# A scatter that waits only for tiles of lower experts, by counts computed on the chip

### What is the reference?

```python
scores = jax.nn.sigmoid(x @ router_w.T)
_, topk_idx = jax.lax.top_k(scores + e_bias[None, :], TOP_K)
topk_w = jnp.take_along_axis(scores, topk_idx, axis=1)
topk_w = topk_w / (topk_w.sum(axis=-1, keepdims=True) + 1e-20)
combine = jnp.zeros((T, E), x.dtype).at[jnp.arange(T)[:, None], topk_idx].add(topk_w)

def step(acc, xs):
    gu_w, d_w, c = xs
    g, u = jnp.split(x @ gu_w.T, 2, axis=1)
    y = jax.nn.silu(g) * u @ d_w.T
    return (acc + c[:, None] * y, None)
```

### Which lines change?

`place_tiles` also computes, for each tile, how many even and how many odd tiles have an expert with a lower number, in units of 16, the count that one scatter adds to its semaphore, and at least 16. The one semaphore of the scatters becomes two, for even and odd tiles. From the third tile on GpSimd loads both counts into a register before a scatter and waits for them; the second tile waits for the first. ScalarE writes into a buffer `y` once the scatter of the tile two before it has landed. Unused tiles get spare entries and spare rows of `out` of their own, 16 times 128 instead of 128.

```diff
--- before.py
+++ after.py
@@ -40,6 +40,7 @@
 STEP = N_TILES0 // (UNITS - UNITS0)
 SPACING = 6
 SKIPPED = 1 << 20
+UNUSED1 = N_TILES1 - T * K1 // P
 
 
 C_ID, C_UP, C_IOTA, C_TOK, C_START = 0, 128, 256, 320, 336
@@ -76,6 +77,7 @@
         self.ones = self.sb(ctx, "ones", [P, P], BF16)
         self.tile_expert = self.sb(ctx, "tile_expert", [P, N_TILES1], I32)
         self.tile_begin = self.sb(ctx, "tile_begin", [P, N_TILES1], I32)
+        self.tile_after = self.sb(ctx, "tile_after", [P, 2, N_TILES1], I32)
         self.ident = self.const[:, C_ID:C_ID + P]
 
     def sb(self, ctx, name, shape, dt=F32):
@@ -932,6 +934,8 @@
         after = sb("after", [P, N_TILES1, E])
         te = sb("te", [P, N_TILES1])
         begin = sb("begin", [P, N_TILES1])
+        first = sb("first", [P, N_TILES1])
+        first_i = sb("first_i", [P, N_TILES1], I32)
 
         router_in = pg.sem("r1_router_in")
         dve = pg.sem("r1_dve")
@@ -1216,11 +1220,20 @@
 
                     link(nc.vector.tensor_tensor(after[:], after[:], all_ends, ALU.mult))
                     link(nc.vector.tensor_reduce(begin[:], after[:], AX.X, ALU.max))
+                    for i in range(2):
+
+                        link(nc.vector.tensor_scalar(first[:], begin[:], float((1 - i) * P), None, ALU.add))
+                        link(nc.vector.tensor_copy(first_i[:], first[:]))
+                        link(nc.vector.tensor_scalar(first_i[:], first_i[:], 8, 4, ALU.logical_shift_right,
+                                                     ALU.logical_shift_left))
+                        link(nc.vector.tensor_copy(first[:], first_i[:]))
+                        link(nc.vector.tensor_scalar(first[:], first[:], 16.0, None, ALU.max))
+                        link(nc.vector.tensor_copy(pg.tile_after[:, i, :], first[:]))
                     link(nc.vector.tensor_tensor(begin[:], start, begin[:], ALU.subtract))
                     link(nc.vector.scalar_tensor_tensor(out=begin[:], in0=te[:], scalar=float(T), in1=begin[:],
                                                         op0=ALU.mult, op1=ALU.add))
 
-                    link(nc.vector.tensor_scalar(begin[:], begin[:], float(E * T), None, ALU.min))
+                    link(nc.vector.tensor_scalar(begin[:], begin[:], float(E * T + (UNUSED1 - 1) * P), None, ALU.min))
                     link(nc.vector.tensor_scalar(te[:], te[:], float(E - 1), None, ALU.min))
                     nc.vector.tensor_copy(pg.tile_begin[:], begin[:])
                     nc.vector.tensor_copy(pg.tile_expert[:], te[:])
@@ -1581,7 +1594,7 @@
         entries_in = [pg.sem(f"{name}entries_in{i}") for i in range(LISTS)]
         rows_in = [pg.sem(f"{name}rows_in{i}") for i in range(ROWS)]
         cleared = pg.sem(name + "cleared")
-        added = pg.sem(name + "added")
+        added = [pg.sem(f"{name}added{i}") for i in range(2)]
         row_turned = pg.sem(name + "row_turned")
         xT_ready = pg.sem(name + "xT_ready")
         gated = pg.sem(name + "gated")
@@ -1591,6 +1604,7 @@
         hT_ready = pg.sem(name + "hT_ready")
         downed = pg.sem(name + "downed")
         y_ready = pg.sem(name + "y_ready")
+        waited = pg.sem(name + "waited")
 
         def entries_landed(eng, j):
             eng.wait_ge(entries_in[j % LISTS], 16 * (j // LISTS + 1))
@@ -1601,7 +1615,7 @@
                 def load_entries(j):
                     if j >= LISTS:
                         entries_landed(sp, j - LISTS)
-                    begin = sp.value_load(pg.tile_begin[0:1, j:j + 1], min_val=0, max_val=E1 * T)
+                    begin = sp.value_load(pg.tile_begin[0:1, j:j + 1], min_val=0, max_val=E1 * T + (UNUSED1 - 1) * P)
                     sp.dma_start(entries[:, j, :], dram["list1"][bass.ds(begin, P), :]
                                  ).then_inc(entries_in[j % LISTS], 16)
 
@@ -1624,12 +1638,18 @@
                         bounds_check=T - 1, oob_is_err=False).then_inc(rows_in[j % ROWS], 16)
 
                 def add(j):
+
+                    if j == 1:
+                        pool.wait_ge(added[0], 16)
+                    for i in range(2 if j >= 2 else 0):
+                        n_before = pool.value_load(pg.tile_after[0:1, i, j:j + 1], min_val=16, max_val=8 * n_tiles)
+                        pool.wait_ge(added[i], n_before)
+                        pool.sem_inc(waited, 1)
                     pool.wait_ge(y_ready, j + 1)
-                    if j:
-                        pool.wait_ge(added, 16 * j)
                     nc.gpsimd.indirect_dma_start(
                         out=total, out_offset=bass.IndirectOffsetOnAxis(ap=entries[:, j, 0:1], axis=0),
-                        in_=y[j % 2], in_offset=None, bounds_check=T + P - 1, compute_op=ALU.add).then_inc(added, 16)
+                        in_=y[j % 2], in_offset=None, bounds_check=T + UNUSED1 * P - 1,
+                        compute_op=ALU.add).then_inc(added[j % 2], 16)
 
 
                 for i in range(ROWS):
@@ -1643,7 +1663,8 @@
                     add(j)
                     if j + ROWS == n_tiles:
                         gather(n_tiles - 1)
-                pool.wait_ge(added, 16 * n_tiles)
+                for i in range(2):
+                    pool.wait_ge(added[i], 8 * n_tiles)
 
             @block.tensor
             def _(pe):
@@ -1721,7 +1742,7 @@
                 def store(j):
                     act.wait_ge(downed, j + 1)
                     if j >= 2:
-                        act.wait_ge(added, 16 * (j - 1))
+                        act.wait_ge(added[j % 2], 16 * (j // 2))
                     nc.scalar.activation(y[j % 2], bank[6 + j % 2][:], ACT.Copy,
                                          scale=entries[:, j, 1:2].bitcast(F32)).then_inc(y_ready, 1)
 
@@ -2214,7 +2235,7 @@
         "beta": np.broadcast_to(a["L1_xattn_gn_beta"].reshape(1, D), (P, D)),
         "decay": decay_table(),
         "unused0": unused_slots(np.arange(N_TILES0 * P) // N_TILES0),
-        "unused1": unused_slots(np.arange(E1 * T + P) % P),
+        "unused1": unused_slots(np.concatenate([np.arange(E1 * T) % P, np.arange(UNUSED1 * P)])),
     }
     nc = bacc.Bacc("TRN2", target_bir_lowering=False, num_devices=1)
     dram, sent = {}, {}
@@ -2224,11 +2245,11 @@
         dram[name] = nc.dram_tensor(f"in_{name}", v.shape, mybir.dt.from_np(v.dtype), kind="ExternalInput").ap()
     dram["rows"] = nc.dram_tensor("rows", (T, D), F32).ap()
     dram["turned_rows"] = nc.dram_tensor("turned_rows", (UNITS, P, KC, UNIT), F32).ap()
-    for layer, slots in ((0, N_TILES0 * P), (1, E1 * T + P)):
+    for layer, slots in ((0, N_TILES0 * P), (1, E1 * T + UNUSED1 * P)):
         dram[f"list{layer}"] = nc.dram_tensor(f"list{layer}", (slots, 2), I32).ap()
     for e in range(2):
         dram[f"total0_{e}"] = nc.dram_tensor(f"total0_{e}", (T + P, D), F32).ap()
-    dram["out"] = nc.dram_tensor("out", (T + P, D), F32, kind="ExternalOutput").ap()
+    dram["out"] = nc.dram_tensor("out", (T + UNUSED1 * P, D), F32, kind="ExternalOutput").ap()
     build(nc, dram)
     r = run_bass_kernel_spmd(nc, [sent], core_ids=[0])
     return np.asarray(r.results[0]["out"])[:T].reshape(B, S, D)
```

### What did one profiled run look like?

One profiled execution on the slowest core, in us unless ns is written; L12 is line 12 of the kernel. 1 busy time (PEld: TensorE's weight loads), 2 busy tenths in 40 slices (PEclk: granted clock), 3 DMA queues, 4 the chain that ended last, 5 costly groups with the idle time before them and its releaser, 6 DMA issues. The chain is left out here.

```text
span 1702.9 us, 18485 instructions
## 1 busy us (share of the span) xinstructions
PE 1358.9 (80%) x5753; PEld 805.8 (47%) x5753; DVE 522.1 (31%) x1354; ACT 406.8 (24%) x691; POOL 662.8 (39%) x621
## 2 busy tenths in 40 slices
PE   0138999599999999962899897888398998999895
PEld 0016676254554545522455676665144454444452
DVE  7885773011111111107101665465011111111110
ACT  3532321011111111103443111331022232222221
POOL 0560577233333333325310432167134444444442
PEclk9968999799999999985899998899699999999998
DMA  9106410299999999937130002741745554444442
GB/s 369 62 0 232 165 63 1 87 338 367 367 386 364 380 359 375 373 101 296 43 111 0 13 1 77 316 77 44 185 72 86 90 91 90 79 88 88 91 59 39
DMA packets 91386, 273.52 MB, mean 161 GB/s; under 512 B 27020, under 2 KB 29836, under 8 KB 77728
## 3 DMA queue, kind: packets, MB, share of 16 engines
q1 hardware_dynamic: 60592, 217.89, 34.7%
q0 software_dynamic: 30720, 54.69, 17.2%
HBM read 224.16 MB, written 52.89 MB: 163 GB/s over the span
## 5 line engine op out<-in xcount | busy, mean ns | idle before, releaser
L1630 POOL DMA_INDIRECT out<-x_res,e_entries x80 | 126.0, 1575 | 257.8 <-DMA out<-x_res,e_entries 179.0
L1667 PE MATMUL bank<-e_gate_up,x_res 128*128 x640 | 223.4, 493 | 0.8 <-ACT x_res L1713 0.8
L1687 PE MATMUL bank<-e_down,x_res 96*128 x320 | 154.3, 605 | 17.2 <-DMA e_down<-in_down 16.6
L1449 PE MATMUL bank<-e_gate_up,e_xT 128*64 128x352 f32 x1024 | 159.8, 464 | 0.7 <-ACT e_xT L1491 0.7
L1404 POOL DMA_INDIRECT total<-e_y,e_targets x64 | 91.9, 1435 | 172.6 <-ACT e_y L1500 158.7
L503 PE MATMUL bank<-r_xnT,s_gate_up 128*128 128x256 f32 (+2 forms) x640 | 149.5, 392 | 3.9 <-DVE x_res L535 3.9
L1667 PEld LDWEIGHTS bank<-e_gate_up,x_res 128*128 128x128 f32 x640 | 116.8, 193 | 66.6 <-issue 4.2
L503 PEld LDWEIGHTS bank<-r_xnT,s_gate_up 128*128 128x128 f32 (+2 forms) x640 | 113.6, 180 | 35.6 <-issue 8.7
L512 PE MATMUL bank<-s_down,s_hT 128*128 128x512 f32 (+2 forms) x256 | 122.0, 618 | 10.2 <-DVE s_hT L530 10.2
L628 POOL DMA_INDIRECT list<-r_entries,r_slots x96 | 94.6, 986 | 82.1 <-DVE r_entries L851 53.7
L1449 PEld LDWEIGHTS bank<-e_gate_up,e_xT 128*64 128x64 f32 x1024 | 80.0, 138 | 83.0 <-issue 59.4
(11 more groups left out here) (272 smaller groups left out, 1900.8 us busy)
## 6 DMA issues: line engine op xcount, KB each, us to landing
e_gate_up<-in_gate_up SPq DMA_DIRECT2D x64, 1408.0 KB, 9.6
e_down<-in_down SPq DMA_DIRECT2D x32, 1024.0 KB, 13.0
e_down_rest<-in_down_rest SPq DMA_DIRECT2D x32, 384.0 KB, 14.8
e_gate_up<-in_gate_up SPq DMA_DIRECT2D x16, 768.0 KB, 17.3
total<-xa_zeros SPq DMA_DIRECT2D x32, 256.0 KB, 4.1
rows<-r_normed SPq DMA_DIRECT2D x32, 256.0 KB, 3.9
e_down<-in_down SPq DMA_DIRECT2D x16, 384.0 KB, 15.0
x_res<-in_x SPq DMA_DIRECT2D x4, 1024.0 KB, 9.0
```

What stands on the lines that cost most here:

```text
L1449: last = nc.tensor.matmul(bank[half][r, 0:W], xT[:, k, r], gate_up[:, i, e, k, half * W:(half + 1) * W], start=(k == 0), stop=(k == KC - 1))
L1630: nc.gpsimd.indirect_dma_start(out=total, out_offset=bass.IndirectOffsetOnAxis(ap=entries[:, j, 0:1], axis=0), in_=y[j % 2], in_offset=Non ...
L1667: last = nc.tensor.matmul(bank[j % 2][:, 0:2 * W], xT[j % 2][:, k, :], gate_up[:, bass.ds(e * (KC * 2 * W) + k * 2 * W, 2 * W)], start=(k ...
L1687: last = nc.tensor.matmul(bank[6 + j % 2][:], hT[0:w, c, :], down[:, bass.ds(e * (NP * D) + c * D, D)], start=(c == 0), stop=(c == NP - 1))
```

### How long did it take before?

| | before |
|---|---|
| time, median of 3 runs (lowest, highest) | 1718.54 us (1711.82, 1723.26) |
| the profiled execution's own time | 1704.7 us |
| its span | 1702.9 us |
| first and last scatter of the expert tiles start | 1241.69 us, 1694.93 us |
| TensorE busy, of the span | 1358.9 us (80%) |
| GpSimd busy, of the span | 662.8 us (39%) |
| from 1420 to 1530 us: TensorE, GpSimd busy of 110 us | 98.56, 50.62 us |
| in the same stretch: granted clock, DMA share | 1.00, 0.49 |

### Faster or slower?

The changed kernel takes 1678.38 us, median of four runs (1675.87 to 1680.77), beside 1720.22 us for the kernel before in the same rounds (1711.82 to 1723.26).

The account below looks back on a forecast made before the run. The prediction took the scatter chain, 5.55 us a tile, as the bound, with TensorE's 5.23 us next: 24 us off, 4 back for first tiles, 3 off for unused tiles, 3 added for the table, about -20 us: 1698 us, range 1683 to 1716.

Parts of the forecast that it names:

- the chain bounds the stage: Expert stage: each accumulating scatter waits for the one before; GpSimd waited 148.2 us for earlier scatters in 330 us.
- The pace of the chain: Expert stage before the change: scatters 5.45 and 5.65 us apart, a mean of 5.55 us per tile.
- TensorE's own period: Inside an expert after the change: likeliest 5.23 us a tile, taking 24 us off over some 75 tiles.
- What experts' first tiles cost: Each expert's first tile still waits for all scatters before it: 15 times 0.3 us, 4 us back.
- The table: Ahead of the expert stage: twelve more linked VectorE steps of about 0.25 us, costing 3 us if nothing hides them.
- The unused tiles: The last tiles of the stage no longer wait for each other: about 3 us less.
- GpSimd's reads fit into the old wait: GpSimd in the expert stage: two table reads and two waits more per tile should fit into the old wait.
- Two scatters in flight delaying each gather: Expert stage: gathers landing 1.6 us later, 5.8 us a tile, about 1740 us; slower by over 1% had chance 0.08.

### Why was the forecast right in the cause and too small in the gain?

The main cause is shown: every accumulating scatter waited for the one before to land, and this chain, not TensorE, set the pace of the second layer's experts; the change lets most tiles out of it. With the changed kernel's table, its reads and its two semaphores all kept, and only the counts set so that each scatter waits for all earlier ones, the kernel took 1745.65 us instead of 1678.38. By that kernel's trace some 28 us of these 67 are the reads of the counts, which then stand behind the landings; the rest is the chain. The mean distance of two scatters was 5.84 us before, in an execution of 1718.13 us (461.01 us over 79 distances), and 5.31 us after (419.86 us); that is 41 us, nearly the whole gain of 42. Before, a scatter started 0.88 us after the landing of the one before; after, the median was 0.14 us, as most scatters no longer wait for a landing but for TensorE's next tile. The forecast was 1698 us, 20 us faster. What failed in it is its pace of the chain, 5.55 us a tile where some 5.77 were measured.

- **That the chain bounds the stage: right.** A rival reading of the same trace was that TensorE starved because gathers are issued late, behind the scatters. With gathers one tile earlier and the chain kept the kernel took 1711.7 us, 0.2% less than before. There TensorE's waits ended with a gather, but the gather was only how the chain reached it.
- **The pace of the chain: the step that was mis-sized.** The forecast took 5.55 us from three starts of scatters in a row. Over the stage, leaving out one hole of 11 us near the end, where the last gather is issued behind a scatter, before the change and after it, the median was 5.60 us and the mean 5.67 in that profile; three landings took 6 us or more. That profile was moreover of a quick execution, 1704.7 us, while the forecast was taken off the median of 1718.54. In a second execution, of 1718.13 us, on another chip, the mean was 5.77 us and the median landing 4.8 us instead of 4.7. That is 0.12 to 0.22 us over 78 distances, 9 to 17 us of the 20 that the forecast missed.
- **TensorE's own period: wrong, 4.96 us and not 5.23.** With the changed kernel's gathers issued one tile earlier TensorE ran without a break and its tiles came 4.96 us apart. The forecast took 5.23 us from a tile of the kernel before, after which it read TensorE as having the next rows in time, since the matmul's row shows no idle time. The row of the weight load beside it shows that TensorE had waited there too:

```profile
1510.61 0.42 PEld L1655 LDWEIGHTS bank<-const,x_res 128*128 128x128 f32 x4 [0.67 <-DMA x_res<-rows,e_entries]
1510.61 0.66 PE L1655 MATMUL bank<-const,x_res 128*128 128x128 f32 x4
```

- On such rows the Trainium skill (Perfetto Trace Analysis, "Tensor Engine Instruction") says that a matmul's reported end is computed from its size and not observed. The trace agrees as far as these two rows go: the weight load idled 0.67 us for the gather, while the matmul's row shows no gap.
- **What experts' first tiles cost: too small, 4 us forecast, 7.5 measured** (412.33 instead of 419.86 us for the stage, with scatters sent to other rows, taken in turn, and no such waits). And one term was missing: about 14 us of gathers that come too late at TensorE's faster pace; that is what is left over after the waits and the hole. The missing and small terms nearly cancelled the wrong period: the forecast put the changed stage at 5.23 us and a little more per tile, and it came out at 5.25 outside the hole. That near match was luck, not a right working. So the total missed mainly by the pace before.
- **The table: right. The unused tiles: more of them, and more gained.** The twelve VectorE steps took 3.17 us, as forecast. The forecast counted some 75 tiles in experts and gave 3 us to the rest. The last eight gathers land in some 3.1 us instead of 4.2, so these eight are probably the unused tiles; the seven distances between them took 36.80 us instead of 44.33.
- **That GpSimd's reads fit into the old wait: right for most tiles, and only because the wait is no longer the bound there.** Scatters come 4.96 us apart with the two reads in between. But where an expert begins at an odd tile, the scatter before is an even tile's, whose count is awaited first, and the second read comes after its landing: with the early gathers ten odd tiles waited so, nine of them 1.55 to 1.56 us from landing to start, where even tiles took 0.92. What that costs the changed kernel was not measured by itself. With counts that wait for everything the reads stood after the landing: 1.56 us from landing to the next scatter at every second tile, 0.91 at the others, and the kernel took 30 us more than the one before.
- **Two scatters in flight delaying each gather, the feared way to be slower: it did not happen.** The gathers' median landing was 4.1 us before and 4.2 after, the scatters' 4.7 and 4.9, and in the second execution of the kernel before, of 1718.13 us, they were 4.2 and 4.8, so even that difference may not be the change's. Most scatters were not in flight together at all: of the 39 landings that the trace after holds and a scatter follows, 12 came after that scatter's start. With the early gathers it was 30 of 79, and TensorE ran without a break.

What stays open: the kernel's executions differ by some 5 us ahead of the expert tiles, and the kernel with its scatters sent to rows in turn by 11, in stages that no edit touched. No run here shows the reason, nor how much of the pace of 5.67 or 5.77 us is the chip's.

### What carries over to other kernels?

A wait that is there for correctness should ask for what it needs: tiles that can't touch the same rows needn't be in a chain, and counts computed on the chip can say which those are. Take the length of a chain from the whole stage, from first to last scatter, and from an execution near the median, not from a few rows; take an engine's own period from a stretch in which neither it nor its weight load waits. Once a chain is cut, look at once at what is issued behind it: here gathers one tile earlier were worth 33 us after the change (30 in the stage itself) and 4 us before it.

### What did the runs show of the hardware?

An accumulating scatter of 128 rows of 2 KB takes 4.7 to 4.9 us from its start on GpSimd to its landing, a gather of the same size 4.1 to 4.2 us, and two scatters to rows of their own may overlap for next to nothing: with the early gathers 30 of 79 started before the one before had landed, by up to 2.1 us, and the median landing of the scatters that overlapped was 4.87 us beside 4.81 us of the others. The Trainium skill (DMA: Bandwidth & Descriptors, "Anatomy of one DMA — SWDGE (gpsimd) path") fits a transfer issued by GpSimd as 2.0 us and its bytes over 436e3. For 256 KB that gives an estimate of 2.6 us; the traces' 4.1 to 4.9 us for indexed rows are longer, and they decide.

Two counts that GpSimd loads and waits for did not show where the scatter waits for its `y` anyway (scatters 4.96 us apart, TensorE without a break), and the second cost 0.65 us (1.56 - 0.91) where its load came between the landing and the next scatter.
